# A transformer kernel on eight cores: all instruction lists and the load order are drawn up anew, 35 of 112 weight chunks stay unsplit in place of 33, and most roundings of the MLP's activations go from ScalarE to VectorE

### What is the reference?

```python
# block 0
ln_out = layernorm(hidden_states, ln1_s, ln1_b)
q, k, v = jnp.split(ln_out @ w_qkv + b_qkv, 3, axis=-1)
x = hidden_states + merge_heads(attention(heads(q), heads(k), heads(v), ltor_mask)) @ w_ao + b_ao
q = layernorm(x, ln2_s, ln2_b) @ w_q + b_q
k, v = jnp.split(encoder_states @ w_kv + b_kv, 2, axis=-1)
x = x + merge_heads(attention(heads(q), heads(k), heads(v), cross_mask)) @ w_co + b_co
x = x + gelu(layernorm(x, ln3_s, ln3_b) @ w1 + b1) @ w2 + b2
# attention: softmax(scores * mask - 10000 * (1 - mask)) @ v, scores = q @ k.T / sqrt(32)
# block 1: the same with one cross-attention (q_w, k_w, v_w, cproj_w) and one MLP (fc_w, proj_w)
```

### What does the change do?

No function of the program changes. All four lists of steps, the set of whole chunks and the order of the loads change. Of the 26 plain first-layer steps and 12 by single batches, 25 and 14 are there after. ScalarE has 2 of the `HH` steps in place of 15, VectorE 29 in place of 16. The first list of `WHOLE` has 33 chunks, the second 35: keys 6 for 4, first layer of the two MLPs 7 for 6, attention outputs 8 for 9; queries, values and second layer keep their number. `r` steps on ScalarE are 77 for 79, `s` steps on VectorE 67 for 69, on GpSimd 10 for 10. Some steps change their engine: ScalarE does 10 `EZ` for 13, 13 `CT` for 15, 5 `CV` for 4, 5 `Eq` for 4, 3 `CH` for 0, and GpSimd 12 `N` for 14.

The lists are cut here to the start of the program and the first MLP on TensorE, and to the MLPs on ScalarE and VectorE.

```diff
 PE_ORDER = """
-D.103 Z.0.0.0 Z.0.0.1 D.102 Z.0.1.1 Z.0.1.0 q.0.0.0 K.0.3 q.0.0.1 q.0.0.3 K.0.1 K.0.2 K.0.0 q.0.0.2 q.0.1.0 S.0.0
-V.0.0.3 V.0.0.0 q.0.1.1 q.0.1.3 V.0.1.2 q.0.1.2 V.0.0.2 V.0.1.3 S.0.1 V.0.0.1 V.0.1.1 T.0.0.3 T.0.0.0 V.0.1.0 K.1.1
...
-Z.2.0.0 K.2.2 K.2.0 Z.2.1.0 Z.2.1.1 h.0.0.9 h.0.0.7 h.0.1.7 h.0.1.9 H.0.4 H.0.2 H.0.0 H.0.6 H.0.10 H.0.13 H.0.1 H.0.5
-H.0.8 F.0.0.2 F.0.1.4 F.0.1.9 H.0.11 F.0.1.2 F.0.0.10 F.0.0.7 H.0.3 F.0.0.4 F.0.0.9 F.0.1.10 F.0.1.7 H.0.12 H.0.15
-F.0.0.1 F.0.1.13 F.0.0.13 F.0.1.1 F.0.1.0 F.0.0.0 H.0.14 F.0.0.5 F.0.0.8 F.0.1.6 F.0.0.6 F.0.0.14 F.0.0.11 F.0.0.3
...
+D.102 D.103 Z.0.0.0 Z.0.0.1 Z.0.1.1 Z.0.1.0 q.0.0.3 K.0.2 K.0.0 q.0.0.1 K.0.1 q.0.0.2 K.0.3 q.0.0.0 q.0.1.0 S.0.0
+q.0.1.2 q.0.1.3 q.0.1.1 V.0.0.3 V.0.1.2 V.0.0.0 V.0.0.1 V.0.1.3 S.0.1 T.0.0.3 V.0.1.1 V.0.0.2 T.0.0.2 K.1.2 A.0.0.2
+A.0.0.3 K.1.1 T.0.0.1 T.0.0.0 K.1.3 A.0.0.0 A.0.0.1 V.0.1.0 T.0.1.1 O.0.0.3 T.0.1.0 T.0.1.3 O.0.0.2 T.0.1.2 O.0.0.1
...
+Z.2.0.0 K.2.2 K.2.0 Z.2.1.0 Z.2.1.1 h.0.0.9 h.0.0.0 h.0.1.0 h.0.1.9 H.0.6 H.0.1 H.0.13 H.0.2 H.0.12 H.0.4 F.0.1.6
+F.0.1.9 H.0.14 F.0.0.9 F.0.0.6 F.0.0.13 H.0.11 F.0.1.13 H.0.15 H.0.3 H.0.5 F.0.0.0 F.0.1.1 F.0.1.14 F.0.0.1 F.0.1.0
+H.0.7 F.0.0.4 F.0.0.14 H.0.8 F.0.0.12 F.0.1.12 F.0.0.2 F.0.0.8 F.0.1.4 H.0.10 F.0.1.2 F.0.0.11 F.0.0.15 F.0.0.7
...
 """
 ACT_ORDER = """
...
-rH.0.10 rH.0.5 rF.0.9 rF.0.2 rF.0.4 rH.0.8 GE.0.2 rH.0.11 GE.0.4 rF.0.10 GE.0.7 GE.0.10 HH.0.10 GE.0.9 rF.0.1 rF.0.13
-rH.0.12 rH.0.15 rF.0.7 GE.0.6 GE.0.13 GE.0.0 GE.0.1 GE.0.5 rH.0.3 rF.0.0 GE.0.8 HH.0.13 rF.0.3 rF.0.12 rF.0.15 rH.0.14
-rF.0.6 HH.0.6 rF.0.5 rF.0.8 GE.0.3 GE.0.15 HH.0.5 rV.2.2 rV.2.0 GE.0.11 GE.0.12 rF.0.14 GE.0.14 rV.2.1 HH.0.14 HH.0.3
-rO.2.2 EZ.3.0.1 Eq.2.0.0 EZ.3.1.0 rV.2.3 X.2.0.3 X.2.0.2 X.2.0.1 X.2.0.0 CT.2.0.2 X.2.1.0 X.2.1.1 rH.1.11 CV.2.1
...
-HH.1.9 rF.1.10 rH.1.3 rH.1.1 HH.1.2 rH.1.14 GE.1.10 GE.1.6 rF.1.12 GE.1.11 GE.1.8 rF.1.4 rF.1.1 rF.1.7 GE.1.7 rF.1.13
-HH.1.7 rF.1.8 rF.1.11 GE.1.4 HH.1.6 rF.1.14 rF.1.6 HH.1.8 GE.1.13 GE.1.14 GE.1.12 GE.1.3 HH.1.4 rF.1.3 GE.1.1 HH.1.12
-HH.1.14 HH.1.3
+cl cw EZ.0.0.1 EZ.0.1.1 SH.0.0 rK.0.1 rK.0.3 rV.0.3 EK.0.0 rV.0.2 Eq.0.0.1 rV.0.0 X.0.0.3 Eq.0.1.0 Eq.0.1.1 X.0.0.2
...
+rF.0.9 EZ.2.0.0 rH.0.1 EZ.2.0.1 EZ.2.1.0 SH.2.1 rF.0.6 rH.0.14 rH.0.11 rH.0.2 GE.0.9 rH.0.3 EK.2.0 GE.0.6 rH.0.15
+rH.0.5 GE.0.13 GE.0.0 rF.0.1 rF.0.13 GE.0.4 rF.0.14 rF.0.0 rH.0.8 GE.0.14 GE.0.12 GE.0.1 rF.0.4 rH.0.7 rF.0.12 rF.0.2
+rH.0.10 GE.0.2 rF.0.15 GE.0.3 GE.0.11 GE.0.15 rF.0.10 rF.0.11 rF.0.5 rF.0.3 GE.0.5 rF.0.7 GE.0.8 GE.0.7 rV.2.2 rV.2.1
+GE.0.10 rV.2.3 EZ.3.0.0 rO.2.2 rV.2.0 X.2.0.3 X.2.0.2 X.2.0.0 X.2.0.1 X.2.1.1 CT.2.0.3 CV.2.0 X.2.1.0 rH.1.10 X.2.1.3
...
+rF.1.3 GE.1.3 rH.1.7 rF.1.14 rF.1.13 GE.1.12 rH.1.1 GE.1.11 rF.1.6 rF.1.7 GE.1.14 rF.1.11 GE.1.13 GE.1.7 HH.1.7 rF.1.1
+GE.1.1 HH.1.14
 """
...
 DVE_ORDER = """
...
-sK.2.2 I.1.1.1 M.1.1.3 N.1.1.1 CA.1.0.1 I.1.1.3 CT.1.1.2 sK.2.0 CA.1.1.0 RO.1.0 ST.2.0 SX.2.0 sH.0.13 RO.1.1 ST.2.1
-EZ.2.0.0 ZN.2.1 SH.2.0 sH.0.4 SL.2.0 sH.0.2 SH.2.1 EK.2.1 SL.2.1 sH.0.0 sH.0.6 sH.0.10 sF.0.9 sH.0.1 HH.0.4 sH.0.11
-sH.0.5 HL.0.4 HH.0.9 HH.0.7 sH.0.8 HL.0.9 HL.0.10 sH.0.12 HL.0.7 HH.0.2 HL.0.2 sH.0.15 sF.0.7 sF.0.10 sF.0.13 sH.0.3
-sF.0.1 sH.0.14 sF.0.12 sF.0.5 HH.0.8 HL.0.6 HH.0.1 HL.0.1 sF.0.8 HL.0.13 HH.0.0 HL.0.0 HL.0.8 sV.2.0 HH.0.15 HH.0.12
-sV.2.2 HL.0.15 sF.0.6 HL.0.12 sF.0.15 sF.0.14 HL.0.14 HL.0.3 RG.0.0 ST.3.0 ZN.3.0 sO.2.2 EZ.3.0.0 RG.0.1 ST.3.1 ZN.3.1
...
+I.1.1.2 I.1.1.3 N.1.1.2 N.1.1.3 CT.1.1.1 CL.1.0.1 sK.2.2 sK.2.0 CA.1.1.0 RO.1.0 ST.2.0 CH.1.1.1 CL.1.1.1 ZN.2.0 sF.0.9
+RO.1.1 ST.2.1 EK.2.1 ZN.2.1 sH.0.1 EZ.2.1.1 sH.0.12 SL.2.1 SH.2.0 SL.2.0 sH.0.13 sH.0.4 sH.0.2 sF.0.6 HH.0.9 sH.0.3
+HH.0.6 sH.0.15 HH.0.13 HL.0.6 sF.0.1 sH.0.11 sF.0.13 HL.0.13 sH.0.8 HH.0.4 sF.0.4 sF.0.14 HH.0.0 HH.0.14 HL.0.0
+HL.0.14 HH.0.1 sH.0.10 HL.0.4 HL.0.1 HH.0.12 sF.0.15 HL.0.12 sF.0.0 sH.0.7 sF.0.2 HH.0.3 HH.0.2 HL.0.2 HH.0.15 sF.0.11
+HH.0.7 sF.0.10 HH.0.5 HL.0.5 HH.0.11 HL.0.15 HL.0.11 sF.0.7 HL.0.7 sV.2.2 HH.0.10 HL.0.10 sV.2.1 sF.0.5 RG.0.0 ST.3.0
...
 """
 WHOLE = """
-F.0.11 H.0.7 H.0.9 H.1.0 H.1.15 H.1.5 H.1.9 K.0.3 K.1.1 K.1.2 K.2.1 O.0.2 O.0.3 O.1.0 O.1.1 O.1.2 O.1.3 O.2.0 O.2.1
-O.2.3 Q.0.0 Q.0.1 Q.0.2 Q.0.3 Q.1.0 Q.1.1 Q.1.2 Q.1.3 Q.2.0 Q.2.1 Q.2.2 Q.2.3 V.0.2
+F.0.8 H.0.0 H.0.9 H.1.0 H.1.15 H.1.2 H.1.5 H.1.9 K.0.0 K.0.2 K.1.1 K.1.2 K.1.3 K.2.1 O.0.1 O.0.3 O.1.0 O.1.1 O.1.3
+O.2.0 O.2.1 O.2.3 Q.0.0 Q.0.1 Q.0.2 Q.0.3 Q.1.0 Q.1.1 Q.1.2 Q.1.3 Q.2.0 Q.2.1 Q.2.2 Q.2.3 V.0.1
 """
 RAW_SLOTS = 14
 SPLIT_SLOTS = 14
...
-SP_FIRST = 'x0 x1 w0 w1 w2 w3 w4 w5 masks w6 enc1 w7 w8 w9 row0 w10 enc2 w11 w12 enc0 w13 w14 w15 enc3 w16 row1'
-SP_LATER = {23: 'row3', 37: 'row2', 42: 'row4'}
+SP_FIRST = 'x0 x1 w0 w1 w2 w3 w4 w5 w6 w7 w8 w9 enc1 masks w10 w11 w12 enc3 w13 w14 enc0 w15 w16 enc2 w17 w18 row0'
+SP_LATER = {20: 'row1', 32: 'row4', 40: 'row2', 50: 'row3'}
 DUMMIES = 9
```

More of the change, by code:

```diff
@@ L28 @@
 PE_ORDER = """
-D.103 Z.0.0.0 Z.0.0.1 D.102 Z.0.1.1 Z.0.1.0 q.0.0.0 K.0.3 q.0.0.1 q.0.0.3 K.0.1 K.0.2 K.0.0 q.0.0.2 q.0.1.0 S.0.0
-V.0.0.3 V.0.0.0 q.0.1.1 q.0.1.3 V.0.1.2 q.0.1.2 V.0.0.2 V.0.1.3 S.0.1 V.0.0.1 V.0.1.1 T.0.0.3 T.0.0.0 V.0.1.0 K.1.1
-T.0.0.2 A.0.0.3 T.0.0.1 K.1.2 A.0.0.0 A.0.0.1 A.0.0.2 T.0.1.3 K.1.3 O.0.0.3 T.0.1.1 T.0.1.0 O.0.0.2 T.0.1.2 A.0.1.0
-A.0.1.1 A.0.1.3 O.0.0.0 O.0.0.1 K.1.0 A.0.1.2 O.0.1.1 O.0.1.3 Z.1.0.1 Z.1.0.0 O.0.1.2 O.0.1.0 q.1.0.2 q.1.0.1 q.1.0.0
-q.1.0.3 V.1.0.0 Z.1.1.0 S.1.0 Z.1.1.1 K.2.3 q.1.1.3 q.1.1.2 q.1.1.0 q.1.1.1 V.1.0.1 V.1.0.2 T.1.0.0 S.1.1 T.1.0.1
@@ L34 @@
-V.1.1.3 V.1.0.3 V.1.1.1 V.1.1.0 V.1.1.2 K.2.1 A.1.0.0 A.1.0.1 T.1.0.3 T.1.0.2 O.1.0.0 O.1.0.1 A.1.0.3 A.1.0.2 T.1.1.0
-T.1.1.1 T.1.1.2 O.1.0.2 T.1.1.3 A.1.1.0 A.1.1.1 O.1.0.3 A.1.1.3 A.1.1.2 O.1.1.0 O.1.1.2 O.1.1.1 O.1.1.3 Z.2.0.1
-Z.2.0.0 K.2.2 K.2.0 Z.2.1.0 Z.2.1.1 h.0.0.9 h.0.0.7 h.0.1.7 h.0.1.9 H.0.4 H.0.2 H.0.0 H.0.6 H.0.10 H.0.13 H.0.1 H.0.5
-H.0.8 F.0.0.2 F.0.1.4 F.0.1.9 H.0.11 F.0.1.2 F.0.0.10 F.0.0.7 H.0.3 F.0.0.4 F.0.0.9 F.0.1.10 F.0.1.7 H.0.12 H.0.15
-F.0.0.1 F.0.1.13 F.0.0.13 F.0.1.1 F.0.1.0 F.0.0.0 H.0.14 F.0.0.5 F.0.0.8 F.0.1.6 F.0.0.6 F.0.0.14 F.0.0.11 F.0.0.3
@@ L39 @@
[L39 to L43, removed]
@@ L44 @@
-H.1.8 F.1.1.15 H.1.13 H.1.4 H.1.7 F.1.0.0 F.1.1.0 F.1.1.5 F.1.0.2 H.1.3 F.1.1.2 H.1.12 F.1.1.10 F.1.1.7 F.1.0.9
-F.1.0.5 H.1.14 F.1.0.6 F.1.0.10 H.1.1 F.1.0.11 F.1.0.7 F.1.1.6 F.1.1.9 F.1.1.11 F.1.0.8 F.1.0.4 F.1.1.4 F.1.1.12
-F.1.1.14 F.1.1.13 F.1.1.8 F.1.0.14 F.1.1.1 F.1.0.3 F.1.1.3 F.1.0.13 F.1.0.1 F.1.0.12 D.100
+D.102 D.103 Z.0.0.0 Z.0.0.1 Z.0.1.1 Z.0.1.0 q.0.0.3 K.0.2 K.0.0 q.0.0.1 K.0.1 q.0.0.2 K.0.3 q.0.0.0 q.0.1.0 S.0.0
+q.0.1.2 q.0.1.3 q.0.1.1 V.0.0.3 V.0.1.2 V.0.0.0 V.0.0.1 V.0.1.3 S.0.1 T.0.0.3 V.0.1.1 V.0.0.2 T.0.0.2 K.1.2 A.0.0.2
@@ new lines @@
+A.0.0.3 K.1.1 T.0.0.1 T.0.0.0 K.1.3 A.0.0.0 A.0.0.1 V.0.1.0 T.0.1.1 O.0.0.3 T.0.1.0 T.0.1.3 O.0.0.2 T.0.1.2 O.0.0.1
+A.0.1.0 A.0.1.1 O.0.0.0 A.0.1.3 A.0.1.2 K.1.0 O.0.1.3 O.0.1.0 Z.1.0.1 Z.1.0.0 O.0.1.2 O.0.1.1 q.1.0.1 q.1.0.0 q.1.0.2
+q.1.0.3 V.1.0.2 Z.1.1.0 Z.1.1.1 S.1.0 q.1.1.3 q.1.1.0 q.1.1.2 q.1.1.1 K.2.3 V.1.0.1 S.1.1 T.1.0.0 V.1.0.0 T.1.0.1
+V.1.0.3 V.1.1.3 V.1.1.0 A.1.0.1 A.1.0.0 T.1.0.3 V.1.1.2 T.1.0.2 O.1.0.0 V.1.1.1 K.2.1 A.1.0.2 A.1.0.3 T.1.1.0 T.1.1.1
+O.1.0.1 T.1.1.2 T.1.1.3 A.1.1.0 A.1.1.1 O.1.0.2 O.1.0.3 A.1.1.3 A.1.1.2 O.1.1.0 O.1.1.1 O.1.1.3 O.1.1.2 Z.2.0.1
@@ new lines @@
+Z.2.0.0 K.2.2 K.2.0 Z.2.1.0 Z.2.1.1 h.0.0.9 h.0.0.0 h.0.1.0 h.0.1.9 H.0.6 H.0.1 H.0.13 H.0.2 H.0.12 H.0.4 F.0.1.6
+F.0.1.9 H.0.14 F.0.0.9 F.0.0.6 F.0.0.13 H.0.11 F.0.1.13 H.0.15 H.0.3 H.0.5 F.0.0.0 F.0.1.1 F.0.1.14 F.0.0.1 F.0.1.0
+H.0.7 F.0.0.4 F.0.0.14 H.0.8 F.0.0.12 F.0.1.12 F.0.0.2 F.0.0.8 F.0.1.4 H.0.10 F.0.1.2 F.0.0.11 F.0.0.15 F.0.0.7
+F.0.0.10 F.0.0.3 F.0.0.5 F.0.1.10 F.0.1.3 F.0.1.11 F.0.1.8 F.0.1.5 Z.3.0.1 Z.3.0.0 F.0.1.7 F.0.1.15 q.2.0.1 q.2.0.0
+q.2.0.3 q.2.0.2 Z.3.1.0 V.2.0.2 Z.3.1.1 S.2.0 q.2.1.1 q.2.1.0 q.2.1.3 q.2.1.2 V.2.1.1 V.2.0.1 V.2.1.2 S.2.1 T.2.0.2
```

55 lines of the change are left out of this document (31 added, 24 removed).

### What did one profiled run look like?

The page is one execution under the profiler, slowest core; times in us unless marked ns, Lnnn a source line. Parts: engine busy times, 40 slices in busy tenths (PEclk is TensorE's granted clock), DMA queues, the critical chain, the costliest instruction groups (busy, mean ns, idle before and its releaser), DMA issues.

```text
span 217.0 us, 4782 instructions; the slowest of 8 cores (213.5 to 217.0 us)
## 1 busy us (share of the span) xinstructions
PE 210.1 (97%) x1586; PEld 176.4 (81%) x1586; DVE 155.0 (71%) x474; ACT 133.9 (62%) x398; POOL 58.1 (27%) x59
## 2 busy tenths in 40 slices
...
GB/s 129 277 337 324 300 213 126 97 148 95 243 128 172 96 0 190 151 206 242 198 235 244 46 230 12 101 110 275 6 5 175 179 214 298 152 3 0 0 0 97
DMA packets 18599, 32.83 MB, mean 151 GB/s; under 512 B 2192, under 2 KB 3344, under 8 KB 18576
## 3 DMA queue, kind: packets, MB, share of 16 engines
...
## 4 chain that ended last, share of the span: by engine, by line
PE 74%; issue 9%; DVE 8%; DMA 3%; ACT 2%; POOL 2%; DVEq 0%; ACTq 0%; POOLq 0%
PE banks L477 14%; PE banks L491 8%; PE banks L494 8%; PE banks L496 7%; PE banks L495 7%; PE banks L579 5%; PE banks L485 4%; PE banks L483 4%; PE banks L481 4%; PE banks L602 4%; DMA w_raw<-in_weights 3%; PE banks L591 3%; PE banks L569 3%; DVE w_lo L813 3%; ACT w_hi L621 2%
## 5 line engine op out<-in xcount | busy, mean ns | idle before, releaser
L813 DVE TENSOR_TENSOR w_lo<-w_raw,w_hi 128x512 fp32r<-128x512 f32 x69 | 53.7, 803 | 11.0 <-ACT w_hi L621 10.9
L621 ACT ACTIVATE w_hi<-w_raw 128x512 fp32r<-128x512 f32 x79 | 46.6, 629 | 17.2 <-DMA w_raw<-in_weights 15.3
L653 ACT ACTIVATE probs<-probs,mn 128x128 f32<-128x128 f32 x96 | 37.2, 391 | 8.1 <-DVE mn L865 8.1
L477 PE MATMUL banks<-src,w_raw 128*128 128x128 f32 (+1 forms) x296 | 36.4, 279 | 1.1 <-issue 1.1
L477 PEld LDWEIGHTS banks<-src,w_raw 128*128 128x128 f32 x296 | 35.0, 192 | 2.8 <-issue 1.8
L997 POOL TENSOR_TENSOR probs<-probs,rsum 128x512 f32<-128x512 f32 x14 | 15.7, 1126 | 47.2 <-DVE rsum L874 47.1
L494 PE MATMUL banks<-w_hi,h_hi 128*128 128x512 f32 x62 | 25.3, 408 | 1.2 <-ACT h_raw L717 1.2
L495 PE MATMUL banks<-w_lo,h_hi 128*128 128x512 f32 x62 | 24.3, 392 | 0.0
L496 PE MATMUL banks<-w_hi,h_lo 128*128 128x512 f32 x62 | 24.2, 390 | 0.0
L989 POOL TENSOR_TENSOR w_lo<-w_raw,w_hi 128x512 fp32r<-128x512 f32 x10 | 14.5, 1453 | 33.8 <-ACT w_hi L621 33.8
L689 ACT ACTIVATE src<-banks,cols 128x128 f32<-128x128 f32 x26 | 10.2, 454 | 18.1 <-PE banks L504 18.1
...
## 6 DMA issues: line engine op xcount, KB each, us to landing
w_raw<-in_weights SPq DMA_DIRECT2D x112, 256.0 KB, 5.1
...
```

The costliest lines, as they stand in the source:

```text
L477: last = nc.tensor.matmul(dst, w[:, block(c)], whole[:, c, at], start=(c == 0), stop=(c == KC - 1))
L621: nc.scalar.activation(w_hi[:, W_SLOT[chunk], :], w_raw[:, RAW_SLOT[chunk], :], ACT.Copy)\
L653: e = nc.scalar.activation(part, part, ACT.Exp, bias=mn[:, t, j:j + 1], scale=-1.0, accum_out=sums[:, t, j:j + 1])
L813: nc.vector.tensor_tensor(w_lo[:, W_SLOT[chunk], :], w_raw[:, RAW_SLOT[chunk], :], w_hi[:, W_SLOT[chunk], :].bitcast(F32), ALU.subtract).t ...
```

### What were the times without the change?

| what | before |
|---|---|
| time, median of 3 runs | 218.86 us (217.28 to 218.87) |
| the profiled execution's own time | 218.79 us |
| its span, slowest core (core 2) | 217.0 us |
| spans of the 8 cores | 213.5 to 217.0 us |
| granted TensorE clock, mean of each core | 0.998 to 1.000 |
| VectorE busy | 155.0 us (71%) |
| ScalarE busy | 133.9 us (62%) |
| GpSimd busy | 58.1 us (27%) |
| DMA, mean over the span | 151 GB/s |
| one low part of a chunk on VectorE, mean | 803 ns |
| one rounding of a chunk on ScalarE, mean | 629 ns |

### Faster or slower?

The edit saved 0.71% of the run time.

The changed kernel takes 216.87 us (median of 13 runs, 216.20 to 217.53), the kernel before 218.23 us in the same series (13 runs). The ratio is 0.9929, with a 95% interval of 0.9904 to 0.9954: 0.7% faster, 1.4 us. On another chip the pair measured 216.44 against 218.64 us, a ratio of 0.9883 (0.9833 to 0.9933).

What follows compares the result with a forecast made beforehand. TensorE was taken to bound the kernel, busy 210.1 of 217.0 us. 218.9 us plus 0.5 of added work less 2.0 of idle time and hidden stalls gave 217.4; predicted 217.5 us, 8 in 10 between 214.6 and 220.6 us.

Steps and rivals of the forecast that it cites:

- TensorE bounds the kernel: Whole kernel: TensorE is busy 210.1 of 217.0 us, so a new order wins only idle time and hidden stalls.
- The added work: TensorE, keys, MLP first layer and output projection: changes in which chunks go unsplit add together about 0.5 us.
- The wait for the activation: First product of the MLP's second layer: TensorE's 1.2 us wait for ScalarE, part of idle time expected to half go.
- the gaps without a releaser: TensorE's 1.1 us of waits with no releaser named, part of the idle time expected to half go.
- stalls too short to show: TensorE: hidden stalls not visible as idle time, of which about 1 us was expected to go.
- The sum: Whole kernel: 218.9 + 0.5 - 2.0 = 217.4 us.
- The other side: Both MLPs, late splits on full VectorE, and a hole after first scores: 1 us lost in three places, 221.5 us; slower by over 1% 0.22.

### Why was the prediction right in its time and wrong in its reason?

The main cause of the 0.7% is that the late landing of weights holds up TensorE hardly any more. In the kernel before, ScalarE's list rounds chunks long before TensorE needs them (16.7 us ahead at the median in the second MLP), so it often stands in front of a chunk that is still being loaded, and behind it stand norm outputs and other roundings, whose results TensorE or VectorE need soon. The number that shows it: with each load after the first 14 cut to half its bytes, and no list touched, the kernel before took 216.24 us in place of 219.40 us, no longer than the changed kernel (216.44 and 216.87 us in its two series on other chips, and 216.37 us in one execution with halved loads too). The halving speeds up every load, so it shows that late chunks are the cause, and not by itself in which rows of the lists; for that there is the trace of the slowest core, where ScalarE's wait of 3.99 us for a chunk of the second MLP ends in a gap of 0.9 us on TensorE, and one of 1.42 us for a chunk of the first MLP ends, by way of VectorE, in the wait of 1.2 us. The Trainium skill, "TensorE: Matmul & The Clock Gate", section "Architectural detail: the array is 16× 32×32, not 1× 128×128", says that ScalarE and VectorE take their instructions strictly first in, first out; the trace agrees, as a norm output of the second MLP started 0.54 us after the late rounding ahead of it, although the transposes it reads were through by then.

Point by point:

- **TensorE bounds the kernel, a new order can win only waits.** Right. TensorE is busy 210.1 us before and 210.4 us after; the span fell by 2.1 us.
- **The added work, 0.5 us.** The sum was about right. From the starts of the steps, a chunk of keys costs 1.73 to 1.82 us unsplit and 1.44 to 1.52 us split, about 0.3 us more; a first-layer chunk taken by batches 1.78 us against 1.43 us; and the projection's chunk 0.86 us a batch against 0.69 to 0.80 us. That makes 0.58 + 0.35 and less 0.12 to 0.34 us, so 0.6 to 0.8 us. One reading in it was wrong: the prediction said that two records in 0.86 us make two unsplit row products of 0.43 us. Nine unsplit projection chunks for two batches are 18 products, and the profile has 36 records of them, so two records make one product of 0.86 us. The subtraction of 0.17 us per batch used the right value, the sentence did not.
- **The wait for the activation (1.2 us) and the gaps without a releaser (1.1 us) will half go, because roundings of activations leave ScalarE.** This is the step that failed. The waits went wholly, but not mainly for that reason. With all 15 roundings still on ScalarE and only the loads halved, the kernel before had the first on no core, kept 0.2 us of the second, and took 216.24 us. And with the 13 roundings put back on ScalarE the changed kernel took 217.23 us beside 216.44 us without that and 218.64 us for the kernel before: 1.4 of 2.2 us stayed, and the intervals of the two overlap (0.9882 to 0.9952 and 0.9833 to 0.9933 of the kernel before). The 1.2 us were not a wait for an activation either. TensorE waited for the low part of one, which VectorE made only after it had stood idle for 2.05 us for a chunk's rounding, held back by the late chunk. The 1.2 us wait was on the slowest core alone, and the 1.1 us without a releaser were 0.2 to 0.6 us on the seven others. That difference between cores of one program pointed to loads that land at another time on each core. The prediction read the slowest core alone.
- **1 us of stalls too short to show.** Not shown in this size. TensorE's busy time grew by 0.3 us with 0.6 to 0.8 us more work, so by this estimate 0.3 to 0.5 us of such stalls went. What else went showed in the profile, and the prediction didn't count it: waits of 0.4 us for z (the normalised input) and of 0.3 to 0.5 us for the queries, which every core had. A wait of 0.6 us for the first norm output at the start is new. With the added work all this comes out about even: with loads halved the two kernels took 216.24 and 216.37 us.
- **The sum, 1.5 us less than 218.9 us.** The kernel before came to 218.2 us over 13 runs, the change to -1.4 us. The size was right and the measured time of 216.87 us in the range of 214.6 to 220.6 us, but that is in part luck, as the terms behind it were others: about no net gain from order and work together, and nearly all of it from late chunks, which the prediction does not name.
- **The other side, VectorE too full in the MLPs.** It did not come. VectorE's busy time rose by 8 us, and TensorE waited for it only at the start of the program; between the scores and the first turn of the probabilities there was no wait.

What stays open: how the gain divides between the later places of the roundings, the order of first and second layer on TensorE in the second MLP (its first second-layer product came 8 us later), the new load order, the norm outputs and roundings moved to VectorE, and why late chunks in the first MLP, which the changed kernel still has (up to 2.95 us of waiting on ScalarE), cost TensorE nothing there in the first trace and 0.5 us on one core in the second. Moving three weight roundings to later places in the old list gave 217.87 us against 218.64 us, just short of clear of noise, and the next late chunks then held up the next activations. So mending two places was not enough.
